# Perceiver block with a routed feed-forward part: the order of work at the boundary between two expert blocks

## Chip, cores and metric

The kernel runs on one core of a Trainium2 chip. The metric is device microseconds of one execution, taken over several runs. TensorE (PE), VectorE (DVE), ScalarE (ACT), GpSimd (POOL) and SyncE (SP) each work through an instruction stream of their own; they meet only in semaphores.

## What is computed

```python
x = x + xattn(ctx_1024, layernorm(x), mask, ...)   # cross-attention, 8 heads
x = x + attn(layernorm(x))                         # softmax(x x^T) x
x = x + ffn(layernorm(x))

def ffn(x):                                        # x_flat: 512 tokens of 512
    shared = silu(x_flat @ shared_w1.T) @ shared_w2.T
    top_k_gates, top_k_idx = top_k(x_flat @ gate_w.T, 2)
    gates = scatter(softmax(top_k_gates))          # 512 x 8 experts
    h = einsum('td,ehd->teh', x_flat, experts_w1)  # hidden size 2048
    expert_out = einsum('teh,edh->ted', silu(h), experts_w2)
    return shared + einsum('ted,te->td', expert_out, gates)
```

The kernel computes an expert only for the tokens that chose it. How many those are is known at run time only.

## The kernel before

The first 700 us are cross-attention. `second_half` projects its output, does the self-attention, routes the tokens and computes the shared feed-forward part; from about 822 us on it works through the experts. This last stretch is where the change lies.

**Blocks.** The tokens of an expert `e` are taken in blocks of 128 (`k` = 0, 1, ...). `all_blocks` is run by each of four engines with its own `block` function: for each of the E = 8 experts it loads two numbers from SBUF into registers (`value_load`, the count of tokens and `n0`, the number of the expert's first block), runs block `k` = 0, and then, if the count is over 128, a loop whose body is the code of a further block. With the given inputs there are 11 blocks: experts 2, 3 and 5 of 0 to 7 have two, the others one. The code of a block therefore stands twice per expert; where the second isn't needed, a branch (L1077) jumps over it. Products are made in three f16 passes, high by high, high by low, low by high (L1525, L1526, L1527), so that they are as good as float32; each matrix is there as a high and a low f16 part.

**One block on TensorE** (`block_`): 8 transposes of the gathered rows `xg`, named `block_rows` in the profile, into two PSUM banks (`rows_transposed`, L1610), then `last_output`, the fourth and last piece of the *previous* block's output product (12 products of 512 columns), then the hidden products of four pieces of 512 (`b_hidden`, 48 products of 128 columns each) and the first three pieces of the output (`b_output`, 12 each), in the order hidden 0, hidden 1, output 0, hidden 2, output 1, hidden 3, output 2.

**The transposed rows** are copied from PSUM to `xb`: the high part by ScalarE (`block_x_hi`, L1195), the low part by VectorE (`block_x_lo`, L1503). The first hidden product waits for both (`s_xh`, `s_xl`).

**Weights.** SyncE loads the 8 pieces (1 MB each) of a later expert into six staging buffers (`w_f`, `heads_t`, `wout_split`). ScalarE makes the high part of a piece (`high`, one operation), VectorE the low part (`low`, 4 operations, L1305). `next_weights` places these between the other operations of a block with `k` = 0; the last three low parts of a block stand at its end, and so ahead of the next block's `block_x_lo` in VectorE's stream.

**ScalarE** also makes silu and the high part of the hidden values, and `block_y`, the previous block's output times the gates; **VectorE** the low part of the hidden values (`hidden_low`, L1500).

**GpSimd** gathers the rows of a block from DRAM (`gather_rows`, an indirect DMA) once the transposes of the block before are done (`s_tr`), and adds finished output rows to the result (`add_rows`, an indirect DMA that accumulates). Between these, `after_waits` puts a tiny operation (L1133, `pool_spare`).

## Time and profile before

| | us |
|---|---|
| runs of the kernel before | 1116.75, 1113.47, 1116.56 (median 1116.56) |
| the profiled execution | 1112.13 |
| its span, first to last instruction | 1110.4 |
| TensorE busy, whole span | 1032.1 (93%) |
| VectorE busy | 785.9 (71%) |
| ScalarE busy | 537.7 (48%) |
| GpSimd busy | 492.5 (44%) |

All views are of one profiled execution, in microseconds from the start of its span. An idle time before an instruction is given in brackets with what released it; "issue" means that nothing is seen that was waited for. An engine's name with a q (PEldq) is its instruction sequencer: branches and loads into registers are found there. The end of a matmul is modelled: a product of 512 columns is shown with 0.38 us while the next one starts after 0.22.

### The profile page before, as it was taken

The numbers are of one execution on the slowest core, as the hardware profiler recorded it, in microseconds if no ns is written. First come the engines' busy times: TensorE is split into PE (matmuls) and PEld (weight loads), VectorE is DVE, ScalarE is ACT, GpSimd is POOL, SyncE is SP. The second block draws the span as 40 slices with busy tenths as digits, with TensorE's granted clock in tenths as the row PEclk, the third lists the DMA queues.
The fourth block names the chain that finished last, engine by engine and source line by source line (L and its number), as shares of the span: only waits on it lengthen the run. The fifth ranks groups of instructions, "written<-read, shape, count | busy, mean of one in ns | idle before, by whom it ended". The sixth has DMA issues, their size and how long they took to land. (4 is left out here: it accounts for less than half of the span.)

```text
span 1110.4 us, 22105 instructions
## 1 busy us (share of the span) xinstructions
PE 1032.1 (93%) x8486; PEld 708.8 (64%) x8486; DVE 785.9 (71%) x1633; ACT 537.7 (48%) x690; POOL 492.5 (44%) x794
## 2 busy tenths in 40 slices
PE   5999999999999999999999989779998889899896
PEld 3455766866857858758668568444456567666664
DVE  6956958959959869689599570578888855368270
ACT  4623535535435445355255341434457747277361
POOL 6532754745726727636557250000474343236130
PEclk9999999999999999999999999889999999899999
DMA  7451363453454453543634241405499974569321
GB/s 254 126 178 55 100 184 105 129 193 101 121 173 119 131 169 110 160 153 105 205 99 121 90 117 55 190 1 195 186 368 370 331 271 145 198 210 341 126 88 21
DMA packets 78187, 177.40 MB, mean 160 GB/s; under 512 B 20982, under 2 KB 41462, under 8 KB 68854
## 3 DMA queue, kind: packets, MB, share of 16 engines
q1 hardware_dynamic: 42672, 112.72, 28.7%
q0 software_dynamic: 21840, 36.75, 12.6%
q10 hardware_dynamic: 13558, 26.34, 6.8%
q8 instruction: 77, 1.26, 0.5%
q14 instruction: 40, 0.33, 0.1%
HBM read 113.86 MB, written 5.24 MB: 107 GB/s over the span
## 5 line engine op out<-in xcount | busy, mean ns | idle before, releaser
L751 PE MATMUL p_u<-probs_t,media_slots 128*128 128x256 f16 (+1 forms) x832 | 225.1, 271 | 11.7 <-DMA probs_t<-probs_turned 11.5
L753 PE MATMUL p_u<-probs_t,media_slots 128*128 128x256 f16 (+1 forms) x832 | 225.5, 271 | 0.0
L752 PE MATMUL p_u<-probs_t,media_slots 128*128 128x256 f16 (+1 forms) x832 | 225.1, 270 | 0.0
L751 PE MATMUL p_sim<-media_cols,q_keyspace 128*128 128x384 f16 (+1 forms) x512 | 173.5, 339 | 0.8 <-DMA media_cols<-probs 0.8
L752 PE MATMUL p_sim<-media_cols,q_keyspace 128*128 128x384 f16 (+1 forms) x512 | 173.5, 339 | 0.0
L753 PE MATMUL p_sim<-media_cols,q_keyspace 128*128 128x384 f16 (+1 forms) x512 | 172.0, 336 | 0.0
L208 POOL DMA_DIRECT2D media_cols<-probs x256 | 125.7, 499 | 44.9 <-DVE probs L549 40.0
L1133 POOL TENSOR_TENSOR pool_spare<-minus_half 128x1 f32<-128x1 f32 x56 | 62.9, 1124 | 176.8 <-DMA out<-block_y,add_rows 69.0
L1305 DVE SCALAR_TENSOR_TENSOR weights_split<-w_f,weights_split 128x512 f16<-128x512 f32 x216 | 134.1, 691 | 9.2 <-ACT weights_split L1195 9.2
L1525 PE MATMUL p_bank<-block_x_hi,weights_split 128*128 128x128 f16 x704 | 126.6, 225 | 13.6 <-DVE block_x_lo L1503 12.3
L221 POOL DMA_DIRECT2D probs_t<-residual x128 | 63.4, 502 | 158.1 <-DVE residual L591 135.5
L563 DVE CUSTOM_DVE_ANT_0 probs<-p_sim,mask_bias 128x384 f32<-128x384 f32 (+1 forms) x128 | 72.4, 585 | 86.4 <-PE p_sim L753 83.9
L326 ACT ACTIVATE media_slots<-media_slots,residual 128x512 f16<-128x512 f32 x104 | 88.8, 873 | 91.6 <-DVE media_slots L512 91.5
L326 ACT ACTIVATE probs_pairs<-probs,residual 128x1728 f16<-128x1728 f32 x64 | 78.5, 1294 | 100.5 <-DVE residual L578 100.5
L1526 PE MATMUL p_bank<-block_x_lo,weights_split 128*128 128x128 f16 x704 | 126.6, 226 | 0.0
L1527 PE MATMUL p_bank<-block_x_hi,weights_split 128*128 128x128 f16 x704 | 126.5, 225 | 0.0
L1195 ACT ACTIVATE weights_split<-w_f 128x2048 f16<-128x2048 f32 x54 | 101.5, 1899 | 22.4 <-DMA w_f<-w 13.5
L221 POOL DMA_DIRECT2D probs_t<-probs_turned x128 | 62.5, 496 | 81.6 <-DVE probs_turned L591 75.2
L1500 DVE TENSOR_TENSOR block_hidden_lo<-block_hidden_f,block_hidden_hi 128x512 f16<-128x512 f32 x44 | 30.4, 691 | 95.4 <-ACT block_hidden_hi L1195 95.4
L751 PEld LDWEIGHTS p_u<-probs_t,media_slots 128*128 128x128 f16 (+1 forms) x832 | 80.5, 97 | 25.9 <-issue 13.5
L753 PEld LDWEIGHTS p_u<-probs_t,media_slots 128*128 128x128 f16 (+1 forms) x832 | 80.2, 96 | 11.8
L752 PEld LDWEIGHTS p_u<-probs_t,media_slots 128*128 128x128 f16 (+1 forms) x832 | 80.2, 96 | 11.6
(276 smaller groups left out, 2303.9 us busy)
## 6 DMA issues: line engine op xcount, KB each, us to landing
w_f<-w SPq DMA_DIRECT2D x54, 1024.0 KB, 6.2
media_slots<-ctx ACTq DMA_DIRECT2D x12, 1536.0 KB, 7.3
media_cols<-probs SPq DMA_DIRECT2D x192, 48.0 KB, 2.1
media_cols<-probs POOLq DMA_DIRECT2D x192, 48.0 KB, 1.9
heads_t<-w SPq DMA_DIRECT2D x9, 1024.0 KB, 6.7
wout_split<-w SPq DMA_DIRECT2D x9, 1024.0 KB, 7.1
probs_t<-residual SPq DMA_DIRECT2D x128, 56.0 KB, 2.4
probs_t<-residual POOLq DMA_DIRECT2D x128, 56.0 KB, 2.1
```

The costliest lines, as they stand in the source:

```text
L208: queue.dma_start(xT[Q * c:Q * c + Q, a, k:k + n, :, :].rearrange("p k t j -> p k (t j)"), turned(g)[Q * a:Q * a + Q, c, :, :, :].rearrang ...
L221: queue.dma_start(pT[t // 2][Q * c:Q * c + Q, t % 2, a, :, :], pturn[t % 2][Q * a:Q * a + Q, c, :, :]).then_inc(ready[t], ONE_DMA)
L326: return act.activation(out_, in_, ACT.Copy, scale=scale)
L563: ins = dve.tensor_tensor_reduce(probs[:, t % 2, lo:hi], psim[c][:, 0:m], mask_b[:, lo:hi], SCALE, LOWEST, ALU.add, ALU.max, cmax[:, t, c: ...
L751: pe.matmul(out_, lhs[0], rhs[0], start=first, stop=False)
L752: pe.matmul(out_, lhs[0], rhs[1], start=False, stop=False)
L753: return pe.matmul(out_, lhs[1], rhs[0], start=False, stop=last)
L1195: return act.activation(out_, in_, ACT.Copy, scale=scale)
L1305: last = dve.scalar_tensor_tensor(lo[:, t, :], wst[staging(s, j, k)[0]][:, t, :], WEIGHT_SCALE, hi[:, t, :], ALU.mult, ALU.subtract)
L1525: pe.matmul(out_, lhs[0], rhs[0], start=first, stop=False)
L1526: pe.matmul(out_, lhs[0], rhs[1], start=False, stop=False)
L1527: return pe.matmul(out_, lhs[1], rhs[0], start=False, stop=last)
```

## The change

Four things. TensorE's `block_` ends with the transposes of the *next* block's rows and with its own last output piece; it no longer begins with them, so that both stand ahead of the branch (and, for the very last block, there is a set of transposes that nobody uses, with a gather for it). ScalarE makes both copies of the transposed rows, one behind the other; VectorE's is gone. `value_load` of the next expert's two numbers is a function `ahead` that each engine calls in the middle of a block with `k` = 0. GpSimd's tail gets a wait for the transposes and the extra gather.

```diff
--- before.py
+++ after.py
@@ -1065,23 +1065,27 @@
     def all_blocks(eng, block):
         eng.wait_ge(s_cnt, 1)
-
-        def expert(e, parity, last):
-            es_ = slice(e, e + 1) if isinstance(e, int) else bass.ds(e, 1)
-            eo_ = slice(E + e, E + e + 1) if isinstance(e, int) else bass.ds(E + e, 1)
-            count = eng.value_load(table[0:1, es_], min_val=0, max_val=TOK)
-            n0 = eng.value_load(table[0:1, eo_], min_val=0, max_val=2 * TOK // P + E)
-            block(e, 0, n0, parity, not last)
+        at = {}
+
+        def load(e):
+            if e < E:
+                at[e] = (eng.value_load(table[0:1, e:e + 1], min_val=0, max_val=TOK),
+                         eng.value_load(table[0:1, E + e:E + e + 1], min_val=0, max_val=2 * TOK // P + E))
+            else:
+                at[E] = eng.value_load(table[0:1, 2 * E:2 * E + 1], min_val=E, max_val=2 * TOK // P + E)
+
+        load(0)
+        for e in range(E):
+            count, n0 = at[e]
+            block(e, 0, n0, 1 - e % 2, e < E - 1, lambda: load(e + 1))
             with eng.If(count > P):
                 with eng.Fori(1, TOK // P) as k:
                     with eng.If(count > k * P):
-                        block(e, k, n0 + k, parity, False)
-
-        for e in range(E):
-            expert(e, 1 - e % 2, e == E - 1)
-        return eng.value_load(table[0:1, 2 * E:2 * E + 1], min_val=E, max_val=2 * TOK // P + E)
+                        block(e, k, n0 + k, 1 - e % 2, False, lambda: None)
+        return at[E]
 
     block = es.enter_context(nc.Block())
 
@@ -1159,7 +1163,7 @@
         gather_rows(slice(0, 1), 0)
         onehots(range(4, E))
 
-        def block_(e, k, n, parity, prefetch):
+        def block_(e, k, n, parity, prefetch, ahead):
             col = slice(e * KB + k, e * KB + k + 1) if isinstance(k, int) else bass.ds(k + e * KB, 1)
             if e == 0 and isinstance(k, int):
                 pool.wait_ge(s_ye, TT)
@@ -1167,6 +1171,7 @@
                 pool.tensor_copy(add_at[:], token_at[:, col]).then_inc(s_at, 1)
                 pool.wait_ge(s_at, 1)
                 pool.tensor_copy(held_at[:], gather_at[:]).then_inc(s_at, 1)
+                ahead()
             else:
                 if e == 1:
                     pool.wait_ge(s_tab, 2)
@@ -1174,13 +1179,16 @@
                 pool.wait_ge(s_at, 3 * n)
                 after_waits(0)
                 gather_rows(col, n)
+                ahead()
                 add_rows(n)
                 pool.tensor_copy(held_at[:], gather_at[:]).then_inc(s_at, 1)
 
         total = all_blocks(pool, block_)
+
+        pool.wait_ge(s_tr, total)
         pool.wait_ge(s_at, 3 * total)
         after_waits(1)
-        pool.tensor_copy(gather_at[:], held_at[:]).then_inc(s_at, 1)
+        gather_rows(slice(0, 1), total)
         add_rows(total)
         pool.wait_ge(s_yr, total + 1)
         pool.wait_ge(s_add, total * 16 + 16)
@@ -1254,7 +1262,7 @@
             act.wait_ge(s_add, n * 16 + 16)
             copy(yb[:], p_y[:], slot_gate[:, 0:1]).then_inc(s_yr, 1)
 
-        def block_(e, k, n, parity, prefetch):
+        def block_(e, k, n, parity, prefetch, ahead):
             def next_weights(*pieces):
                 if prefetch:
                     for piece in pieces:
@@ -1269,7 +1277,8 @@
                 copy(bT[0][:, j, :], bf[:, j % 2, :]).then_inc(s_bhh, 1)
 
             act.wait_ge(s_tr, n + 1)
-            copy(xb[0][:], p_x[0].rearrange("p (t q) -> p t q", q=P)).then_inc(s_xh, 1)
+            for h, ready in enumerate((s_xh, s_xl)):
+                copy(xb[h][:], p_x[h].rearrange("p (t q) -> p t q", q=P)).then_inc(ready, 1)
             next_weights(0)
             if e == 0 and isinstance(k, int):
                 act.wait_ge(s_tab, 1)
@@ -1285,6 +1294,7 @@
             silu(0)
             next_weights(2)
             silu(1)
+            ahead()
             next_weights(3, 4)
             silu(2)
             next_weights(5, 6)
@@ -1489,7 +1499,7 @@
             low(1, j, 0, 1, j)
             low(1, j, 1, 1, j)
 
-        def block_(e, k, n, parity, prefetch):
+        def block_(e, k, n, parity, prefetch, ahead):
             def next_weights(*pieces):
                 if prefetch:
                     for piece in pieces:
@@ -1499,8 +1509,6 @@
                 dve.wait_ge(s_bhh, n * NJ + (j + 1))
                 dve.tensor_tensor(bT[1][:, j, :], bf[:, j % 2, :], bT[0][:, j, :], ALU.subtract).then_inc(s_bl, 1)
 
-            dve.wait_ge(s_tr, n + 1)
-            dve.tensor_copy(xb[1][:], p_x[1].rearrange("p (t q) -> p t q", q=P)).then_inc(s_xl, 1)
             if e == 0 and isinstance(k, int):
                 for i in range(TT):
                     dve.wait_ge(s_yp, (NJ - 1) * TT + i + 1)
@@ -1511,6 +1519,7 @@
             hidden_low(0)
             next_weights(1)
             hidden_low(1)
+            ahead()
             next_weights(2, 3)
             hidden_low(2)
             next_weights(4)
@@ -1620,15 +1629,7 @@
         pe.wait_ge(s_tab, 1)
         slot_table(range(1, E))
 
-        def last_output(e, parity, n):
-            low_ready(pe, e + 1, NJ - 1, 1)
-            pe.wait_ge(s_bl, n * NJ)
-            w = split_weights(parity, NJ - 1, 1)
-            for ht in range(HT):
-                last = product(p_y[:], [v[:, NJ - 1, ht * P:(ht + 1) * P] for v in bT], [v[:, ht, :] for v in w], False, ht == HT - 1)
-            last.then_inc(s_by, 1)
-
-        def block_(e, k, n, parity, prefetch):
+        def block_(e, k, n, parity, prefetch, ahead):
             def b_hidden(j):
                 if isinstance(k, int):
                     low_ready(pe, e + 1, j, 0)
@@ -1649,26 +1650,25 @@
                 pe.wait_ge(s_bl, n * NJ + (j + 1))
                 w = split_weights(parity, j, 1)
                 for ht in range(HT):
-                    product(p_y[:], [v[:, j, ht * P:(ht + 1) * P] for v in bT], [v[:, ht, :] for v in w], j == 0 and ht == 0, False)
-
+                    last = product(p_y[:], [v[:, j, ht * P:(ht + 1) * P] for v in bT], [v[:, ht, :] for v in w],
+                                   j == 0 and ht == 0, j == NJ - 1 and ht == HT - 1)
+                return last
 
             first = e == 0 and isinstance(k, int)
-            if not first:
-                pe.wait_ge(s_bf, n * NJ)
-                rows_transposed(n)
-                if isinstance(k, int):
-                    last_output(e - 1, 1 - parity, n)
-                else:
-                    last_output(e, parity, n)
             pe.wait_ge(s_xh, n + 1)
             pe.wait_ge(s_xl, n + 1)
             b_hidden(0)
             for j in range(1, NJ):
                 b_hidden(j)
                 b_output(j - 1)
-
-        total = all_blocks(pe, block_)
-        last_output(E - 1, 1 - (E - 1) % 2, total)
+                if j == 1:
+                    ahead()
+
+            pe.wait_ge(s_bf, n * NJ + NJ)
+            rows_transposed(n + 1)
+            b_output(NJ - 1).then_inc(s_by, 1)
+
+        all_blocks(pe, block_)
 
 
 # ---- launch: one core; inputs laid out for the program ----
```

TensorE at the boundary between two experts, before: from the end of the loop that may hold further blocks to the first products of the next expert's block. `counts` is the table from which the registers are loaded.

```order
L1078 COMPARE_AND_BRANCH
L1077 UNCONDITIONAL_BRANCH
L1074 TENSOR_LOAD counts
L1074 ISA x2
L1075 TENSOR_LOAD counts
L1075 ISA x2
L1657 REGISTER_ALU
L1607 ISA [waits block_hidden_ready]
L1610 MATMUL p_bank<-ident_f,block_rows 128x128 [waits block_rows_gathered]
L1610 MATMUL p_bank<-ident_f,block_rows 128x128 x7
L1525 MATMUL p_bank<-weights_split,block_hidden_hi 128x512 [waits block_hidden_lo_ready,w2_lo_ready]
```

The same place after the change:

```order
L1616 ISA [waits block_hidden_ready]
L1619 MATMUL p_bank<-ident_f,block_rows 128x128 [waits block_rows_gathered]
L1619 MATMUL p_bank<-ident_f,block_rows 128x128 x7
L1534 MATMUL p_bank<-weights_split,block_hidden_hi 128x512 [waits block_hidden_lo_ready]
...
L1085 COMPARE_AND_BRANCH
L1084 UNCONDITIONAL_BRANCH
L1658 REGISTER_ALU
L1534 MATMUL p_bank<-block_x_hi,weights_split 128x128 [waits w1_lo_ready,block_x_lo_ready,block_x_hi_ready]
```

The transposes and the last output stand ahead of the branch now, and between the branch and the first hidden product only one register operation is left; the two loads are gone from here (they follow the first output piece of the block).

ScalarE at the start of an expert's first block, before:

```order
L1195 ACTIVATE block_x_hi<-p_bank 128x512 [waits block_rows_transposed]
L1195 ACTIVATE weights_split<-heads_t 128x2048 [waits w_loaded4]
L1254 ISA [waits slot_gate_ready,block_product]
L1195 ACTIVATE block_y<-p_bank,slot_gate 128x512 [waits rows_added]
L1195 ACTIVATE weights_split<-wout_split 128x2048 [waits w_loaded5]
```

and after:

```order
L1203 ACTIVATE block_x_hi<-p_bank 128x512 [waits block_rows_transposed]
L1203 ACTIVATE block_x_lo<-p_bank 128x512
L1203 ACTIVATE weights_split<-w_f_2 128x2048 [waits w_loaded2]
L1262 ISA [waits slot_gate_ready,block_product]
L1203 ACTIVATE block_y<-p_bank,slot_gate 128x512 [waits rows_added]
```

One more copy stands ahead of the first weight piece.

## Rows read from the trace of the kernel before

**Rows 1.** Waits of TensorE, 820 to 1110 us: in total, times, longest.
```profile
PE p_bank L1610 <- issue: 13.1, 7, 4.4
PE p_bank L1525 <- DVE block_x_lo L1503: 12.3, 3, 4.1
```

**Rows 2.** TensorE in order of time, blocks 0 to 1: start, length, operation.
```profile
839.90 0.38 PE L1525 MATMUL p_bank<-weights_split,block_hidden_hi 128*128 128x512 f16 x1
...
842.28 0.38 PE L1527 MATMUL p_bank<-weights_split,block_hidden_lo 128*128 128x512 f16 x1
846.11 0.91 PE L1610 MATMUL p_bank<-ident_f,block_rows 128*128 128x128 f16 x8 [3.45 <-issue]
...
850.83 0.22 PE L1525 MATMUL p_bank<-block_x_hi,weights_split 128*128 128x128 f16 x1
...
856.19 0.38 PE L1525 MATMUL p_bank<-weights_split,block_hidden_hi 128*128 128x512 f16 x1
```

**Rows 3.** TensorE in order of time, at the later boundaries and the end.
```profile
873.91 1.03 PE L1610 MATMUL p_bank<-ident_f,block_rows 128*128 128x128 f16 x8 [4.43 <-issue]
...
904.24 0.23 PE L1525 MATMUL p_bank<-block_x_hi,weights_split 128*128 128x128 f16 x1 [4.10 <-DVE block_x_lo L1503]
...
911.22 0.38 PE L1525 MATMUL p_bank<-weights_split,block_hidden_hi 128*128 128x512 f16 x1
...
924.76 0.62 PE L1610 MATMUL p_bank<-ident_f,block_rows 128*128 128x128 f16 x8 [0.24 <-issue]
...
953.59 0.27 PE L1525 MATMUL p_bank<-block_x_hi,weights_split 128*128 128x128 f16 x1 [4.10 <-DVE block_x_lo L1503]
...
961.48 0.38 PE L1525 MATMUL p_bank<-weights_split,block_hidden_hi 128*128 128x512 f16 x1
...
999.24 0.23 PE L1610 MATMUL p_bank<-ident_f,block_rows 128*128 128x128 f16 x1 [2.54 <-issue]
...
1073.95 0.62 PE L1610 MATMUL p_bank<-ident_f,block_rows 128*128 128x128 f16 x8 [2.01 <-issue]
...
1099.01 0.39 PE L1525 MATMUL p_bank<-weights_split,block_hidden_hi 128*128 128x512 f16 x1 [1.33 <-issue]
```

**Rows 4.** TensorE's sequencer, branch L1077, one window each; last its count load.
```profile
L1077 PEldq COMPARE_BRANCH  x1: 4888/4888/4888, 839.6 to 839.6; - x1
...
L1077 PEldq COMPARE_BRANCH  x1: 5869/5869/5869, 866.4 to 866.4; - x1
...
L1077 PEldq COMPARE_BRANCH  x1: 80/80/80, 894.0 to 894.0; - x1
...
L1077 PEldq COMPARE_BRANCH  x1: 3987/3987/3987, 993.6 to 993.6; - x1
...
L1077 PEldq COMPARE_BRANCH  x1: 3527/3527/3527, 1068.9 to 1068.9; - x1
...
L1074 PEldq TENSOR_LOAD <-counts x1: 319/319/319, 844.5 to 844.5; - x1
```

**Rows 5.** ScalarE in order of time, blocks 2 to 3.
```profile
897.59 0.60 ACT L1195 ACTIVATE block_x_hi<-p_bank 128x512 f16<-128x512 f16 x1
```

**Rows 6.** VectorE in order of time, blocks 2 to 3 and 6 to 7.
```profile
901.26 2.50 DVE L1305 SCALAR_TENSOR_TENSOR weights_split<-wout_split,weights_split 128x512 f16<-128x512 f32 x4
903.67 0.42 DVE L1503 COPY block_x_lo<-p_bank 128x512 f16<-128x512 f16 x1
...
1003.26 0.42 DVE L1503 COPY block_x_lo<-p_bank 128x512 f16<-128x512 f16 x1
```

**Rows 7.** GpSimd in order of time, blocks 2 to 3 and 6 to 7.
```profile
897.72 0.67 POOL L1133 TENSOR_TENSOR pool_spare<-minus_half 128x1 f32<-128x1 f32 x1 [3.01 <-PE p_bank L1610]
...
1000.03 3.37 POOL L1133 TENSOR_TENSOR pool_spare<-minus_half 128x1 f32<-128x1 f32 x1 [5.72 <-PE p_bank L1610]
...
1003.60 2.54 POOL L1133 TENSOR_TENSOR pool_spare<-minus_half 128x1 f32<-128x1 f32 x1
```

**Rows 8.** Gathers of `block_rows` on GpSimd, 11 of them, from issue to landing.
```profile
DMA to landing us min/median/max: 3.2/6.4/12.0
```

## Prediction, made before the change was run

> **What bounds the kernel now.** I read the waits of TensorE in the last stretch first, since the change touches nothing before it: over 820 to 1110 us TensorE idles almost only in two ways, 13.1 us in 7 pieces put down to "issue" ahead of the transposes of L1610, and 12.3 us in 3 pieces behind VectorE's copy `block_x_lo` [rows 1]. TensorE sets the end of this stretch, so these idles, and the slow clock that follows them, are what there is to win. Then I read TensorE in order of time at the block boundaries. There are 11 blocks. I number them 0 to 10; seven are the first block of their expert after the first one, three are a second block of the same expert (blocks 3, 5, 8). Three kinds of boundary can be told apart.
>
> Kind A, expert to next expert with no second block (0 to 1, 1 to 2, 6 to 7, 9 to 10): TensorE stands still ahead of the transposes, for 3.45, 4.43, 2.54 and 2.01 us [rows 2, 3]. The sequencer's rows say why. The branch L1077 that skips the body for further blocks took 4.89, 5.87, 3.99 and 3.53 us there; where it is not jumped over, 0.08 us [rows 4]. At the first of these the first count load starts at 844.5 and the transposes at 846.11 [rows 2, 4]: 1.57 us more for the two loads and what follows them. So the idle is the branch plus 1.57 us less the lead that the queued products give. The lead is seen in the first: the branch starts at 839.6, just ahead of the 12 products of the third output (from 839.90 on, one per 0.216 us by 842.28 less 839.90 over 11), whose pitch ends at 842.50: 2.90 us. 4.89 + 0.06 + 1.57 - 2.90 = 3.62, and the row's 3.45 plus the 0.17 us by which a modelled end stands beyond its pitch is 3.62. The mechanism closes to the second digit.
>
> Kind B, first to second block of an expert (2 to 3, 4 to 5, 7 to 8): the transposes follow at once, but the next block's products start 4.10 us late [rows 3]: VectorE has 12 low-part operations queued ahead of its copy `block_x_lo`, which starts only at 903.67 [rows 6], while ScalarE's copy started at 897.59, with no idle ahead of it [rows 5].
>
> Kind C, second block to next expert (3 to 4, 5 to 6, 8 to 9): 0.24 us, all of it issue [rows 3]. At the very end the last output waits 1.33 us for the same kind of branch [rows 3].
>
> After each long idle TensorE runs slow. After 4.10 us the 96 products of the first two hidden pieces took 911.22 - 904.24 = 6.98 us, and 961.48 - 953.59 = 7.89 us, against 856.19 - 850.83 = 5.36 us where they follow other work [rows 2, 3]: 1.62 and 2.53 us lost, the granted clock being at its lower level (1.2 GHz) for part of it. After the 3.45 us idle, transposes and output took 850.83 - 846.11 = 4.72 us against 8 x 0.056 + 12 x 0.216 = 3.04: 1.68 us.
>
> **The change, part by part.** (1) *x copies by ScalarE alone.* The second copy costs ScalarE at most the first one's 0.60 us [rows 5] and leaves VectorE. From the transposes' end, both copies are there after some 0.04 + 2 x 0.60 = 1.25 us, while the last output that now always follows the transposes takes 2.59 us. That cover holds as long as ScalarE reaches the copies within 1.3 us of the transposes; in kind B it did so at once [rows 5]. So kind B's wait goes: 4.10 + 0.17 = 4.27 us three times is 12.8, and the slow clock behind it, 1.62 + 2.53 + 1.62 = 5.8 (I take the third as the first). **18.6 us.** What is late next there? VectorE's queue: it still has about 6.2 us of low parts from the transposes on (12 at 0.60, four taking 2.50 in [rows 6], less the one microsecond already done), but the next thing TensorE wants of it is the first hidden low part at 2.6 + 5.4 = 8.0 us after the transposes. Nothing.
>
> (2) *Transposes and last output ahead of the branch.* This doesn't shorten the branch: the jump, its target's distance and the idle behind it stay, they only stand elsewhere, between last output and first hidden product. The lead stays too, since 12 output products again stand last before it; I take 2.87 us (12 x 0.216 + 5 x 0.056). It needs the last hidden low part before the transposes end, which VectorE gave in time in the trace.
>
> (3) *Counts loaded in mid-block.* The 1.57 us leave the boundary. What remains between branch and product is one register operation and a wait, about 0.3 us from the same rows. In mid-block the loads stand behind 12 queued output products, 2.6 us of work against 1.5 us of loads, so on TensorE they are free. On ScalarE and VectorE they follow a short operation (0.6 us), so each may idle by half a microsecond to 1 us per expert; both had idle there. Bounds 0 and 7 x 1 us; I take 1 us for this and all small things together, since neither was the one waited for there.
>
> Kind A now: 4.89, 5.87, 3.99 and 3.53 us plus 0.3 less 2.87 gives 2.3, 3.3, 1.4 and 1.0 us, 8.0 in all, against 3.62 + 4.60 + 2.71 + 2.18 = 13.1. Clock: the 2.01 us idle was followed by a slow stretch too (I price it like the first's, 1.68), the 1.33 us at the end by products at 0.39 us, full speed [rows 3]. So I let it fall after 2.3 and 3.3 us (1.62 each) and not after 1.4 and 1.0, which lie nearest to that 1.33. Before: 13.1 + 4 x 1.68 = 19.8. After: 8.0 + 3.2 = 11.2. **8.6 us**; 5.4 if the clock falls all four times.
>
> Kind C: 3 x (0.24 + 0.17) = **1.2 us**; without the loads the loop's few branches fit into the lead.
>
> The end: 1.33 + 0.17 us go, transposes of rows nobody needs come in (0.45): **1.0 us**. GpSimd's extra gather for them is issued one block earlier.
>
> Sum: 18.6 + 8.6 + 1.2 + 1.0 - 1 = 28.4 us, 25.2 with four falls of the clock. The profiled execution took 1112.1 us, which is 4.4 under the median of the runs, 1116.6; the forecast is made on the median: **1088 us**.
>
> **The rivals.** *R1, GpSimd gets its rows out too late.* The transposes move 2.6 us and more ahead, and so does the time when the gathered rows must be there. GpSimd's small operations don't run freely beside VectorE: ahead of one gather the first took 3.37 us and the next 2.54 [rows 7], where such a one is otherwise 0.67 or less. The 3.37 us ended at 1003.40, just after VectorE started its `block_x_lo` copy at 1003.26 [rows 6, 7]. That copy, which reads PSUM, is what the change takes away. Now GpSimd waits for the end of the whole string, 12 + 4 low parts, some 8.6 us after the transposes; the gather goes at about 10 and lands after 6.4 us, at most 12.0 [rows 8], so at 16 to 22 us, and the next transposes come 21.6 us (B) or 23 to 25 (A) after the last. It fits, barely at the worst. If a gather is late by 1 to 3 us at two or three places, with the clock behind it, 5 to 9 us of the gain are lost: 1093 to 1097. The Trainium skill, GPSIMD Engine Reference, section Specifications, says that GpSimd shares its SBUF interfaces with VectorE and contends with instructions that have two SBUF inputs; by this rule the low parts would hold GpSimd off, and a copy from PSUM would not. The rows agree in the first string and not in the second: at 897.72 GpSimd got in within 0.67 us in the middle of low parts [rows 7]. *R2, slower than before.* The same mechanism, decided at one point: if the gather leaves later than some 15 us after the transposes, because GpSimd misses VectorE's pauses both at 8.6 us and at the loads in mid-block, it leaves at about 21, lands at 27 to 28 and stops TensorE for 5 to 6 us. It would have to do that at every first block of an expert, 7 times (5.5 + 1.6), 50 us against 28: about 1138. Where it happens at four, it is a draw (1116). VectorE has pauses in every block, so this is unlikely. *R3, the branch is cheaper where it now stands.* If more of the jump is covered (the wait for the last low part is early, the queue deeper than I see) kind A's 8.0 + 3.2 us go as well: 1077. Against it: the lead is limited by what the queue holds. *R4, the copies aren't covered.* ScalarE comes to them late, since in kind A it has its last weight piece (1.89 us) and mid-block loads ahead; each late microsecond beyond 1.3 counts. At 4 boundaries by 1 us and with the clock falling everywhere: 1088 + 3.2 + 4 = 1095. *R5*: kind B's wait is only replaced by another of like size and nothing moves: 1088 + 19 = 1107, still faster.
>
> **How the numbers follow.** The forecast, 1083 to 1093: 0.57. R1 or R4, 1093 to 1100: 0.24. R3, 1074 to 1083: 0.10. R5, 1100 to 1113: 0.05. R2: 0.04, of which half is slower and half a draw. The range 1080 to 1100 leaves out R2, R5 and the farther half of R3; it holds the sum's own bounds (four falls of the clock, 3 us more; loads at 7 us). A measurement of this kernel tells 0.3%, 3.4 us, from no change. Faster 0.95, same 0.03, slower 0.02.
>
> **What would show each step.** In TensorE's rows: no idle ahead of any transposes; no `block_x_lo` wait at the three B boundaries and 5.4 us for the 96 products there; at the four A boundaries an idle of 2.3, 3.3, 1.4 and 1.0 us put down to issue ahead of the first hidden product, with the sequencer's branch rows still 3.5 to 6 us long; two slow stretches there rather than four. ScalarE's two copies within 1.3 us of the transposes. The forecast is wrong if the branch rows shrink or grow, if idle ahead of the transposes with a DMA as its releaser appears (R1), or if the first product waits for a ScalarE copy (R4).

## The result and the profile after

| | before | after |
|---|---|---|
| runs, median (us) | 1116.56 (1113.47 to 1116.75) | 1100.19 (1098.17 to 1100.92) |
| ratio, 95% interval | | 0.9858 [0.9825, 0.9891] |
| profiled execution, its span | 1112.13, 1110.4 | 1098.17, 1096.4 |
| from block 0's first hidden product to the end of the span | 1110.4 - 822.4 = 288.0 | 1096.4 - 828.1 = 268.3 |

The kernel is 16.4 us faster; 28.4 were forecast, and 1100.19 lies 0.2 us outside the range. In the last row, the stretch that the change touches, 19.7 us are gone. That is one execution of each kernel: a second profile of the changed kernel gives 15.6 (the first experiment below). Ahead of this stretch nothing is gained: block 0 began 5.7 us later in the profiled execution of after. No run ties this to the change, and chance is as large: in the twelve profiles of the experiments below block 0 began between 819.6 and 829.3, and with one and the same kernel at 827.6 and at 822.8. But both profiles of the changed kernel began late, so that it is chance here is likely and not shown.

Busy time of each engine on the page after:

```profile
PE 1026.7 (94%) x8494; PEld 707.5 (65%) x8494; DVE 782.2 (71%) x1622; ACT 542.0 (49%) x701; POOL 467.7 (43%) x796
```

TensorE's waits after, 820 to 1110 us (total, times, longest), against [rows 1]:

```profile
PE p_bank L1534 <- issue: 9.9, 5, 3.1
PE p_bank L1536 <- issue: 4.8, 2, 3.7
PE p_bank L1534 <- DVE weights_split L1315: 3.4, 2, 1.9
```

VectorE's `block_x_lo` (12.3 us) is gone, and nothing stands ahead of the transposes (L1619). Yet "issue" still has 14.7 us (1.2 of the 9.9 belong to block 0, before and after), at products of `block_x_hi`. In order of time (L1534 to L1536 are the three passes):

```profile
848.20 0.61 PE L1619 MATMUL p_bank<-ident_f,block_rows 128*128 128x128 f16 x8
...
854.46 0.22 PE L1534 MATMUL p_bank<-block_x_hi,weights_split 128*128 128x128 f16 x1 [3.06 <-issue]
...
859.61 0.27 PE L1536 MATMUL p_bank<-block_x_hi,weights_split 128*128 128x128 f16 x1 [3.71 <-issue]
...
882.99 0.22 PE L1534 MATMUL p_bank<-block_x_hi,weights_split 128*128 128x128 f16 x1 [1.56 <-DVE weights_split L1315]
...
886.99 0.27 PE L1534 MATMUL p_bank<-block_x_hi,weights_split 128*128 128x128 f16 x1 [2.50 <-issue]
...
905.51 0.61 PE L1619 MATMUL p_bank<-ident_f,block_rows 128*128 128x128 f16 x8
...
908.55 0.22 PE L1534 MATMUL p_bank<-block_x_hi,weights_split 128*128 128x128 f16 x1
...
913.91 0.38 PE L1534 MATMUL p_bank<-weights_split,block_hidden_hi 128*128 128x512 f16 x1
...
996.71 0.22 PE L1534 MATMUL p_bank<-block_x_hi,weights_split 128*128 128x128 f16 x1 [1.89 <-DVE weights_split L1315]
...
1000.50 0.22 PE L1534 MATMUL p_bank<-block_x_hi,weights_split 128*128 128x128 f16 x1 [2.13 <-issue]
...
1064.77 0.22 PE L1534 MATMUL p_bank<-block_x_hi,weights_split 128*128 128x128 f16 x1 [1.04 <-issue]
...
1067.63 0.22 PE L1536 MATMUL p_bank<-block_x_hi,weights_split 128*128 128x128 f16 x1 [1.08 <-issue]
```

At a kind B boundary (905.51 to 913.91) the 96 products follow at once and take 5.36 us. At each of the four kind A boundaries there are now **two** idles: one ahead of the first hidden product, and one 23, 24, 27 and 29 products later, where the engine has no data to wait for. Where the first is put down to VectorE, the branch ends 0.27 us ahead of the product, just as it does at 854.46, so it is the branch there too (sequencer, one window each; compare [rows 4]):

```profile
L1084 PEldq COMPARE_BRANCH  x1: 5859/5859/5859, 848.3 to 848.3; - x1
...
L1084 PEldq COMPARE_BRANCH  x1: 4360/4360/4360, 878.4 to 878.4; - x1
...
L1084 PEldq COMPARE_BRANCH  x1: 4692/4692/4692, 991.8 to 991.8; - x1
...
L1084 PEldq COMPARE_BRANCH  x1: 3838/3838/3838, 1060.7 to 1060.7; - x1
```

What comes in both idles is seen on the DMA queues. Windows 848.4 to 851.7, 851.7 to 852.7 and 857.1 to 858.1 us of after (queue, kind: packets, MB, share of 16 engines; a packet counts whole in the window in which it starts, so a share can pass 100%):

```profile
q1 hardware_dynamic: 165, 1.22, 88.8%
q0 software_dynamic: 57, 0.08, 13.9%
...
q1 hardware_dynamic: 56, 0.39, 100.2%
q8 instruction: 1, 0.02, 5.5%
...
q1 hardware_dynamic: 57, 0.39, 111.8%
q8 instruction: 1, 0.02, 5.5%
```

A packet of 16 KB of instructions starts at 851.78, and 2.41 us later (854.19) the branch ends; the next such packet starts at 857.15, and 2.46 us later (859.61) the products resume. Before, the two started at 841.95 and 845.73, and the second was in time: TensorE had transposes and an output piece to do from 846.11 to 850.83 [rows 2]. Those are what the change moved ahead of the branch. Window 845.6 to 846.7 us of the kernel before:

```profile
q8 instruction: 1, 0.02, 5.1%
```

The Trainium skill, Runtime: NRT & Kernel Launch, section Instruction fetch mechanics, says that code is refilled in blocks of 16 KiB, 256 instructions, and that a taken branch out of the window forces a DMA fetch. The packets agree: they have 16,384 bytes, and each of these branches has one in it. The section also gives TensorE's instruction memory as 2048 instructions. Room for so many spares nothing here: the jump passes one block's code, some 250 products of two instructions each, and a packet is fetched at every jump all the same.

ScalarE's two copies at the boundary of 905.51 end 1.3 us ahead of the product that needs them. GpSimd gets in at once there and issues the gather 2.8 us after the transposes began. At 0 to 1, where the transposes began at 848.20, it does not: one small operation takes 6.04 us beside VectorE's low parts, and the gather leaves 10.7 us after the transposes. Last, how long the gathers take to land (min, median, max):

```profile
906.16 0.60 ACT L1203 ACTIVATE block_x_hi<-p_bank 128x512 f16<-128x512 f16 x1
906.65 0.59 ACT L1203 ACTIVATE block_x_lo<-p_bank 128x512 f16<-128x512 f16 x1
```

```profile
851.43 6.04 POOL L1137 TENSOR_TENSOR pool_spare<-minus_half 128x1 f32<-128x1 f32 x1 [8.07 <-DMA out<-block_y,add_rows]
...
858.86 1.02 POOL L1144 DMA_INDIRECT block_rows<-ffn_rows,gather_rows  x1 [0.19 <-issue]
...
906.29 0.67 POOL L1137 TENSOR_TENSOR pool_spare<-minus_half 128x1 f32<-128x1 f32 x1 [11.38 <-PE p_bank L1619]
...
908.32 1.29 POOL L1144 DMA_INDIRECT block_rows<-ffn_rows,gather_rows  x1
```

```profile
DMA to landing us min/median/max: 3.4/7.0/11.9
```

### The profile page after: what moved, and what is told of

Read it like the earlier page. It is cut to its first block and busy times, and to the rows that moved or that the text cites. A ratio compares the mean times of both kernels' runs of the same rounds, so it can differ in the third digit from the quotient of the medians.

```text
span 1096.4 us, 22112 instructions
## 1 busy us (share of the span) xinstructions
PE 1026.7 (94%) x8494; PEld 707.5 (65%) x8494; DVE 782.2 (71%) x1622; ACT 542.0 (49%) x701; POOL 467.7 (43%) x796
## 5 line engine op out<-in xcount | busy, mean ns | idle before, releaser
L1534 PE MATMUL p_bank<-block_x_hi,weights_split 128*128 128x128 f16 x704 | 124.0, 223 | 13.3 <-issue 9.9
L1536 PE MATMUL p_bank<-block_x_hi,weights_split 128*128 128x128 f16 x704 | 124.0, 223 | 4.8 <-issue 4.8
L1535 PE MATMUL p_bank<-block_x_lo,weights_split 128*128 128x128 f16 x704 | 124.0, 223 | 0.0
L1137 POOL TENSOR_TENSOR pool_spare<-minus_half 128x1 f32<-128x1 f32 x57 | 28.0, 491 | 182.8 <-DMA out<-block_y,add_rows 75.0
L753 PEld LDWEIGHTS p_u<-probs_t,media_slots 128*128 128x128 f16 (+1 forms) x832 | 80.7, 97 | 12.3
L1510 DVE TENSOR_TENSOR block_hidden_lo<-block_hidden_f,block_hidden_hi 128x512 f16<-128x512 f32 x44 | 30.4, 690 | 75.7 <-ACT block_hidden_hi L1203 75.7
```

The costliest lines, as they stand in the source:

```text
L753: return pe.matmul(out_, lhs[1], rhs[0], start=False, stop=last)
L1534: pe.matmul(out_, lhs[0], rhs[0], start=first, stop=False)
L1535: pe.matmul(out_, lhs[0], rhs[1], start=False, stop=False)
L1536: return pe.matmul(out_, lhs[1], rhs[0], start=False, stop=last)
```

## Experiments

All ratios are against the kernel before, run on the same chip in turn. "First" and "second idles" are those of the four kind A boundaries in order; "the stretch" is the time from block 0's first hidden product to the end of the profiled span.

**The change again**, without an edit.

> The changed kernel once more, beside the others on one chip. Theory T (the stretch of the expert blocks is 19.7 us shorter; the rest of its distance to before is chance of one execution): about 19 to 20 us faster than before. Rival V (the change also makes the first 820 us some 3 to 5 us longer, by where its code or data lies): 14 to 17 us faster, and the first hidden product of block 0 starts 4 to 6 us later than before in this profile too.

1102.08 us, 0.9881 [0.9850, 0.9912]. First idles 3.24, 1.42, 1.97, 0.95; second ones 4.14, 2.53, 2.49, 1.41. The second idle is no accident of one execution:

```profile
861.32 0.27 PE L1536 MATMUL p_bank<-block_x_hi,weights_split 128*128 128x128 f16 x1 [4.14 <-issue]
```

But the kernel is only 14.1 us faster, where theory T expected 19 to 20, and block 0 began at 829.0, 6.6 us later than before: both as rival V had it. Most of T's miss lies in the stretch itself, which took 272.4 us, 15.6 less than before and not 19.7. Kind A took 25.2 us here: 8.3 of first and 11.2 of second idles, and 5.7 of slow clock at three boundaries. A late block 0 is no mark of the change (829.3 in a kernel with the old order, below), yet V is not ruled out.

**One part alone: the copies.** The kernel before, plus

```diff
-            copy(xb[0][:], p_x[0].rearrange("p (t q) -> p t q", q=P)).then_inc(s_xh, 1)
+            for h, ready in enumerate((s_xh, s_xl)):
+                copy(xb[h][:], p_x[h].rearrange("p (t q) -> p t q", q=P)).then_inc(ready, 1)
...
-            dve.wait_ge(s_tr, n + 1)
-            dve.tensor_copy(xb[1][:], p_x[1].rearrange("p (t q) -> p t q", q=P)).then_inc(s_xl, 1)
```

> Before, with one part of the change alone: ScalarE makes both copies of the transposed rows. Theory T: the three waits of 4.1 us and the slow clock behind them go, 18.6 us faster than before; the idles ahead of the transposes stay as they were. Rival (the wait is replaced by one on ScalarE): under 10 us faster.

1097.74 us, 0.9840 [0.9808, 0.9872]; the stretch from block 0 on takes 269.8 us, 18.2 less than before (forecast 18.6). No `block_x_lo` wait is left; what remains is

```profile
PE p_bank L1609 <- issue: 14.6, 7, 4.6
```

The four idles of kind A are 3.41, 4.04, 4.60 and 1.89 us, 1.5 us more than in the profile of before. So this one part brings the whole gain of the change. The other two, taken together, bring nothing on top of it.

**The order undone.** After, with transposes and last output behind the branch again, and GpSimd's tail as before:

```diff
             first = e == 0 and isinstance(k, int)
+            if not first:
+                pe.wait_ge(s_bf, n * NJ)
+                rows_transposed(n)
+                ...
+                    last_output(e - 1, 1 - parity, n)
...
-            pe.wait_ge(s_bf, n * NJ + NJ)
-            rows_transposed(n + 1)
-            b_output(NJ - 1).then_inc(s_by, 1)
```

> The changed kernel with the transposes and the last output put back behind the branch; both copies by ScalarE and loads in mid-block stay. Theory T (two instruction fetches follow the jump, and the second was hidden behind transposes and last output): no second idle among the hidden products, idle ahead of the transposes is branch less 2.6 us; kind A costs 14 to 15 us instead of the 21 of the changed kernel: 5 to 6 us faster than the changed kernel. Rival U (the second idle comes from loads in mid-block, ScalarE's extra copy or contention): the second idle stays, and the kernel is as fast as or slower than the changed one.

1087.44 us, 0.9757 [0.9727, 0.9788]: taking the new order out of the change makes it 14.6 us *faster*, where 5 to 6 were expected. There is one idle per boundary, ahead of the transposes (4.12, 1.84, 2.51, 0.63), and no second one. Kind A takes 13.0 us (9.8 of idles, 3.2 of slow clock; 14 to 15 were expected); the changed kernel beside it took 25.2 and not 21. The stretch is 11.9 us shorter than there, and the rest of the 14.6 lies outside of it or between executions. Set against the copies alone (1097.74), the mid-block loads bring 10.3 us once the order is left as it was.

**The code shifted.** After, with 34 products that nobody reads, at 728.6 to 730.5 us, well ahead of the experts. Each is a weight load and a matmul, so all expert code lies 68 instructions later; nothing else is edited.

```diff
+        for _ in range(34):
+            pe.matmul(pb[0][:, 0:P], ident16[:], ident16[:], start=True, stop=True)
         for i in range(TT):
             pe.wait_ge(s_n3, i + 1)
```

> The changed kernel with 34 extra products that nobody reads, made once, in an idle time of TensorE before the feed-forward part. They only move the later code by 68 instructions. Theory T with 16 KB pages of code: the first hidden products after the jump then lie at the start of a page instead of 23 to 29 products before its end, the second fetch is covered by some 118 products, and the second idles (3.7, 2.5, 2.1, 1.1 us in the changed kernel's profile) are gone: 9 to 11 us faster than the changed kernel. Rival U (the second idle is no matter of code position): no change, or 2 us slower for the extra products.

1083.66 us, 0.9718 [0.9689, 0.9748], with more work than after has: 18.4 us less than the changed kernel beside it, where 9 to 11 were expected. The first idles stay (the fourth is 0.78), the second ones are gone, and of the four boundaries only the third is followed by slow products:

```profile
852.38 0.22 PE L1534 MATMUL p_bank<-block_x_hi,weights_split 128*128 128x128 f16 x1 [3.09 <-issue]
...
876.26 0.22 PE L1534 MATMUL p_bank<-block_x_hi,weights_split 128*128 128x128 f16 x1 [2.19 <-DVE weights_split L1315]
...
986.73 0.22 PE L1534 MATMUL p_bank<-block_x_hi,weights_split 128*128 128x128 f16 x1 [2.68 <-issue]
```

Not all of the gain is the second idle's. The stretch is 15.6 us shorter than in the repetition of the change. The second idles are 11.2 of it; 4.0 come from less slow clock at the kind A boundaries, and 1.6 from block 0, whose own 96 products, slow in before and after (7.0 us), ran at full speed here (5.4); longer first idles take 1.2 back. Why the clock held in block 0 is not shown. Nor does the length of an idle alone decide it: it fell after 2.68 us here and not after 3.09.

**The order alone**, copy on VectorE and loads behind the branch as before (the diff of `block_` on TensorE and of GpSimd's tail, without the rest).

> The change's new order on TensorE alone (transposes and last output ahead of the branch), with VectorE's copy and the loads at the boundary as before. Theory T: kind A loses the cover of the second fetch (10 us in all) and gains nothing, kind B keeps its 4.1 us waits; about 7 us slower than before, 1120 to 1126. Rival W (the order is what gains, the copies and loads help): faster than before.

1122.26 us, 1.0069 [1.0042, 1.0097]: slower than before, by about the 7 us expected, but not in the way expected. Seven times the products wait 4.1 us for VectorE, which comes to its copy after the low parts:

```profile
PE p_bank L1536 <- DVE block_x_lo L1513: 28.6, 7, 4.1
```

The second idle, for which 10 us were expected, came only at 0 to 1:

```profile
855.94 0.27 PE L1538 MATMUL p_bank<-block_x_hi,weights_split 128*128 128x128 f16 x1 [1.37 <-issue]
```

There the wait for VectorE let the first product start 1.6 us after the branch's end, at the other three 3.2 to 3.4 us after it, and there the next code came in time. The waits for VectorE covered the fetch and cost four times 4.1 us themselves; that some 7 us came out all the same is luck.

**The mid-block loads alone** (`ahead`, with order and copies as before):

> Before, with the count loads in mid-block alone. Theory T: the boundary idles shrink by 1.4 us, but at 6 to 7 and 9 to 10 VectorE's copy is due soon after, so only some 2.8 us come of the four; 1.2 us at the three boundaries of kind C, 0.6 at the end: 4 to 5 us faster than before.

1113.02 us, 0.9994 [0.9973, 1.0014]: no change, where 4 to 5 us were expected. The idles ahead of the transposes did shrink (3.63, 3.02, 1.74, 0.61: 9.0 us where before had 12.4 at the same four). But TensorE then came sooner to a product that waits for VectorE's late copy; two of the waits at kind B grew from 4.10 to 4.49 and 4.81 us. At 6 to 7, VectorE and then TensorE:

```profile
994.94 7.30 DVE L1312 SCALAR_TENSOR_TENSOR weights_split<-w_f,weights_split 128x512 f16<-128x512 f32 x12
1002.16 0.42 DVE L1510 COPY block_x_lo<-p_bank 128x512 f16<-128x512 f16 x1
```

```profile
1002.68 0.22 PE L1533 MATMUL p_bank<-block_x_hi,weights_split 128*128 128x128 f16 x1 [2.14 <-issue]
```

The row says "issue", yet the product starts 0.10 us after the copy's end, and so at 1077.83 too (3.27). The parts of the change don't add up: each of the two later ones is worth something only once VectorE's copy is gone.

**The code shifted by 196 instructions**, 98 products in place of 34.

> The changed kernel with 98 unread extra products instead of 34: the code moves by 196 instructions, so that the jump's target lies in the middle of a 16 KB page. Theory T: the second idle comes back, but only some 52 to 58 products after the first one instead of 23 to 29, and shorter by what the additional products cover (about 1.7 us): some 2.0 us from block 0 to 1, under 1 at 1 to 2 and 6 to 7, none at 9 to 10. Rival U: no idle there, or one at the old place.

One execution, 1090.83 us, so its time is not compared. If the second idle marks the edge of a block of 256 instructions, 196 more push it back by 98 products, or, 60 short of a whole block, 30 products on: from 23 to 53. It came after 53 products at 0 to 1, and after 54 and 57 at the next two:

```profile
854.45 0.22 PE L1536 MATMUL p_bank<-block_x_hi,weights_split 128*128 128x128 f16 x1 [0.51 <-issue]
...
880.88 0.22 PE L1534 MATMUL p_bank<-block_x_hi,weights_split 128*128 128x128 f16 x1 [2.57 <-issue]
```

The place came out as forecast. The sizes did not: 0.51, 2.57, 1.28 and none, where about 2.0, under 1, under 1 and none were expected. When the packet starts behind the branch differs too much from one to the next (3.2, 3.7 and 4.3 us at these three).

**More work between branch and product**: the shifted version, with the transposes moved into the third output piece, so that 18 output products instead of 12 stand behind them.

```diff
-                b_output(j - 1)
+                b_output(j - 1, range(HT) if j < NJ - 1 else range(2))
...
             rows_transposed(n + 1)
+            b_output(NJ - 2, range(2, HT))
             b_output(NJ - 1).then_inc(s_by, 1)
```

> The kernel with 34 extra products, and besides the transposes stand in the middle of the third output piece instead of behind it, so that the last 17 products queued ahead of the branch are all long ones (0.216 us). Theory T (what is queued at the branch covers it): the lead grows from 2.9 to 3.7 us, four idles of kind A shrink by 0.8 us each: about 3 us faster than the one with 34 products, 32 to 36 us faster than before. Rival: the lead is given by the wait for the last low part and not by the queue; no change.

1085.56 us, 0.9751 [0.9719, 0.9784]: nothing won, where about 3 us were expected. The lead grew from 2.9 us to 3.1 to 3.2 and not to 3.7: the branch now starts 0.2 to 0.3 us after the end of VectorE's last low hidden part, for which TensorE waits ahead of the last output, so it can't start earlier. First idles 3.14, 2.04, 3.29, 0.54.

**The kernel before, with the same 34 products**, to see whether the padding is good for itself:

> The kernel before with the same 34 unread products ahead of the wait for the counts, so that its expert code is shifted by 68 instructions as in e3_pad34. Theory (the products only matter where a second fetch of code stands open after the branch, and before the change that fetch lies behind transposes and last output): no gain at the boundaries; waits of TensorE ahead of the transposes some 13 us in 7 pieces, x_lo waits some 12.3 us in 3; 1112 to 1117 us, 1.6 us less than before at most, from a full clock in block 0. Rival (the padding helps whatever the order is, by a better place of all code or a better clock): the same 14 to 18 us as it gave to the changed kernel, 1098 to 1102.

1117.87 us, 1.0027 [1.0004, 1.0050]: it isn't. It was even a little slower. What its profile shows for that was not forecast: there the edge of a block came two products into the last output, and at 0 to 1 TensorE stood still on it:

```profile
857.13 0.61 PE L1527 MATMUL p_bank<-weights_split,block_hidden_lo 128*128 128x512 f16 x1 [2.31 <-issue]
```

(This profiled execution was the slowest of its ten, 1122.97 us.)

**The shifted version with the loads back behind the branch**, and, beside it, **the shifted version once more**:

```diff
-            block(e, 0, n0, 1 - e % 2, e < E - 1, lambda: load(e + 1))
+            block(e, 0, n0, 1 - e % 2, e < E - 1, lambda: None)
...
+            load(e + 1)
         return at[E]
```

> e3_pad34 with the two count loads back behind the branch, the rest kept. Sum of the prediction's part (3): 1.3 to 1.6 us more at each of the four A boundaries, 0.3 to 0.4 at each C boundary, 0.6 at the end, so 6.5 to 8 us slower than e3_pad34, about 1091, and 2 to 5 us more where a longer idle lets the clock fall. Rival (the loads are covered by the lead anyway, or shift the code to a better place): within 2 us of e3_pad34.

> e3_pad34 once more, beside the two kernels before it. If the padding's gain is a matter of the place of the code it comes again: 1082 to 1087 us, no second idle behind the first 20 to 30 hidden products of any expert, first idles 3.1, 2.2, 2.7 and 0.8 within 0.7 us each. If it was chance of one compile or one chip: back at 1095 to 1102.

Loads back: 1093.81 us, 0.9807 [0.9776, 0.9838]. Without that edit: 1084.60 us, 0.9734 [0.9701, 0.9767]. The mid-block loads are worth 9.2 us here (forecast 6.5 to 8 and the clock). TensorE's idles at the boundaries, whatever they are put down to, were 14.8 us in 7 pieces with the loads back and 10.4 in 4 in the repetition, with 2.9 us more of slow clock; the rest of the 9.2 is the modelled ends and the difference between executions. The repetition again has no second idle. Its third first idle is 4.38 us where 2.7 was expected within 0.7: that branch took 7.18 us. The same code, jumped over in the same way, costs between 3.3 and 7.2 us. Why?

**The weight transfers taken away.** In all profiles the last two branches, when no weights are left to load, are short (3.3 to 3.9 us). So each later weight piece is loaded only to a sixteenth; the experts from the second on then compute with weights left over in the staging buffers, and the output is not what the kernel should give:

```diff
-                    sp.dma_start(wst[staging(s, j, k)[0]], w[s, j]).then_inc(s_wl[staging(s, j, k)[0]], 16)
+                    small = s >= 2 and replaced(s, j, k) is not None
+                    part = (slice(None), slice(0, 1), slice(0, 128)) if small else (slice(None),) * 3
+                    sp.dma_start(wst[staging(s, j, k)[0]][part], w[s, j][part]).then_inc(s_wl[staging(s, j, k)[0]], 16)
```

> The changed kernel, but SyncE's loads of the experts' weight pieces (all that follow the first use of each staging buffer) carry a sixteenth of their 1 MB; the rest of a staging buffer keeps older weights, so experts from the second on compute with wrong weights. Everything else, also every wait, stays. It measures whether the code that a taken branch fetches queues behind the weight transfers. Theory: it does; with the DMA engines nearly idle the 16 KB packet starts some 1.0 us after the branch does, so all four branches of the A boundaries take 3.3 to 3.9 us (as the fourth and the last do already in all runs), the first idles are 0.5 to 1.1 us, the second idles 0.5 to 1.5, the clock does not fall there: 21 us of kind A become 6 to 9, the kernel 1086 to 1090. Rival (the length has to do with the jump or the code alone): branches 5.9, 4.4, 4.7 and 3.8 as in the changed kernel, second idles 2 to 4 us, 1098 to 1102.

1083.11 us, 0.9743 [0.9723, 0.9763]; by that ratio 1087.9 beside a before of 1116.56, so 12 us less than after. The branches of the first two kind A boundaries (the third took 3.35 us):

```profile
L1084 PEldq COMPARE_BRANCH  x1: 3530/3530/3530, 843.4 to 843.4; - x1
...
L1084 PEldq COMPARE_BRANCH  x1: 3356/3356/3356, 869.4 to 869.4; - x1
```

First idles 0.73, 0.55, 0.55, 0.90, second ones 1.86, 1.22, 1.41, 1.03 (the first of them above the 1.5 expected, and 1.6 us of slow clock behind it), so that kind A takes 11.2 us, where 6 to 9 were expected:

```profile
847.15 0.22 PE L1536 MATMUL p_bank<-block_x_hi,weights_split 128*128 128x128 f16 x1 [0.73 <-issue]
...
850.45 0.26 PE L1538 MATMUL p_bank<-block_x_hi,weights_split 128*128 128x128 f16 x1 [1.86 <-issue]
```

What a branch takes beyond some 3.4 us is thus its fetch queueing behind the weights; the 3.4 us, and second idles of 1.0 to 1.9 us, stay with hardly any weights in transit.

## Why the prediction was wrong, point by point

**Kind B, 18.6 us: right.** The copies alone gave 18.2, and after shows neither wait nor slow clock there. **Kind C and the end, 1.2 and 1.0 us:** no idle is left there; the two sizes were not measured by themselves. **Loads in mid-block** cost TensorE nothing, as said, and the 1 us set aside for the other engines wasn't needed.

**Kind A is the step that failed.** "What remains between branch and product is one register operation and a wait, about 0.3 us" holds to 0.03 us: every first product starts 0.27 us after its branch ends. The first idles add up to 7.55 + 4 x 0.17 = 8.2 us against 8.0, though singly they differ (3.06, 1.56, 1.89, 1.04 for 2.3, 3.3, 1.4, 1.0), since the branches came out in another order of length. The clock fell at the first two boundaries, as forecast: 2 x 1.4 = 2.8 us for 3.2. That is luck in part: the second of these first idles was 1.56 us and not 3.3, with a second idle of 2.50 behind it, and in the repetition the clock fell at three boundaries (5.7 us). Mean busy time and granted clock in windows over these four stretches of products:

```profile
854.00:866.00 12.00, 7.83 (x101) 7.27 (x102) 5.66 (x10) 3.90 (x6) 7.27 (x10) 0.72 0.94 350
883.00:893.00 10.00, 7.50 (x99) 7.05 (x100) 6.42 (x12) 4.45 (x6) 2.12 (x1) 0.83 1.02 371
996.00:1005.00 9.00, 6.16 (x99) 5.72 (x100) 6.68 (x13) 4.71 (x6) 2.22 (x2) 1.00 1.03 369
1064.00:1072.00 8.00, 6.14 (x99) 5.72 (x100) 4.04 (x7) 2.40 (x5) 3.31 (x6) 1.00 0.39 71
```

(After the length come the busy time of PE, PEld, DVE, ACT and POOL with the number of instructions, then the granted clock, the share of the DMA engines and GB/s.) What the step left out is that the code behind the jump is itself fetched in pieces. The second idles cost 9.42 + 4 x 0.17 = **10.1 us**. With them kind A takes 8.2 + 10.1 + 2.8 = 21.1 us instead of 11.2, more than the 19.8 of before. The sum with this one term replaced is 18.6 + 19.8 - 21.1 + 1.2 + 1.0 = 19.5; the stretch gave 19.7. With the 25.2 us of the repetition it is 15.4; there the stretch gave 15.6. The prediction treated transposes and last output as work that may stand on either side of the branch; they were the cover of the second fetch. The code shifted by 68 instructions shows it from the other side: without the second idle the kernel gains 32.5 and 30.4 us, measured twice, about the 28.4 forecast and the 1.6 of block 0.

**Rivals.** R1 and R2 (GpSimd's rows late) cost nothing: no transposes waited. R1's delay did come, at one boundary of ten: at 0 to 1 the small operation took 6.04 us and the gather left 10.7 us after the transposes began (7.0 before the change). It landed 17.8 us after them, and the next transposes came only after 30.0. At the others it was out after 1.6 to 2.8 us, so the change did not shut GpSimd out as a rule. R4 (copies uncovered) didn't come about, with 1.3 us to spare, and neither did R5, although the time lies in its band: nothing took the place of kind B's wait. R3 named the right quantity, the price of the jump, but had it fall, and it rose. None held the second fetch. The range took in the sum's own bounds, but none for a new wait behind the branch. That the time came so near to the range is not to the prediction's credit: the stretch alone gives 1096.9 with the 19.7 us of the first profile and 1101.0 with the 15.6 of the second, and the missing term cost 10 us or more in both.

**The better version** is the shifted one: 1083.66 and 1084.60 us, faster than before and than after. It holds only for this length of code. The order undone (1087.44) gives up 3.8 us of it, 1.6 of them the clock in block 0, and showed no second idle in its profile.

## What to carry to other kernels

Work between a branch and the next long run of code isn't dead weight: before moving it ahead of the branch, count the instructions from the jump's target on and ask which work covers the next fetch. Look at the instruction packets on the DMA queues where TensorE idles by "issue" in the middle of products that have all their data. And test the parts of a change singly: here the copies alone gave what the whole change gave, and the new order, with the code where it lay, took back what the mid-block loads added.

## What the runs showed of the hardware that was not expected

**A taken branch waits on the data queues.** Over the 14 profiles there are 70 long branches of TensorE behind 820 us, each with a 16 KB packet in it. In the 31 with the DMA engines idle the packet started 0.92 to 1.07 us after the branch; where weights were in transit, 1.2 to 4.7 us after. From the packet's start to the branch's end it was 2.3 to 2.9 us in 68 of 70; in the other two a second packet ran beside it, and it was some 4.1. With idle engines, window 844.2 to 845.3 us of the kernel without weight transfers, the only packet in it:

```profile
q8 instruction: 1, 0.02, 6.1%
```

**The next block of code** is asked for only late: its packet started 0.65 to 1.5 us after the branch's end with idle engines and mostly 2 to 4 us after it with busy ones, and where products stood still for it, another 2.2 to 2.9 us passed before they went on. What TensorE has to do from the code of the first block must last that long. Why this second wait was short at some boundaries with busy engines (0.65 us at 6 to 7 of the kernel before), and what a schedule of weight loads that pauses around the branch would give, wasn't tried.

**Two labels misled**: "VectorE weights_split" at 882.99, where the branch was the cause, and "issue" at 1002.68 of the loads alone, where it was VectorE's copy. Both were settled by the end time of the supposed cause.
